# Attention matrix built transposed and left unnormalized in an eight-core graph network kernel

## The chip, the cores and the metric

The kernel runs on all 8 cores of one Trainium2 chip. The 128 graphs are split evenly: each core gets 16 graphs, as 8 pairs, and the weights whole. No core talks to another. The metric is the device time in microseconds (us) of the slowest core. Each core has TensorE (PE, matrix products into eight PSUM banks), VectorE (DVE), ScalarE (ACT), GpSimd (POOL, which works on SBUF alone here) and SyncE (SP, which issues the DMAs), each with a queue of its own that runs in the order of the program, tied to the others by semaphores.

## The reference

Four graph layers over x (128 graphs, 128 nodes, 256 features) with residuals and layer norms between. What matters here is the last one, a three-hop attention layer (shortened; X is the normalized output of layer 3):

```python
def _L3_gnn_ref(X, A, Wv, bv, aw, ab, Wk, bk):
    Xw = X @ Wv + bv
    sj = Xw @ aw[:d, 0]
    si = Xw @ aw[d:, 0]
    e = leaky_relu(sj[:, None, :] + si[:, :, None] + ab[0], negative_slope=0.2)
    alpha_matrix = A * exp(e)
    transition = alpha_matrix / (sum(alpha_matrix, axis=-1, keepdims=True) + 1e-12)
    H, Xk = 0, X
    for k in range(3):
        H = H + Xk @ Wk[k] + bk[k]
        Xk = transition @ Xk
    return relu(H)
...
out = _layernorm(x3 + _L3_gnn_ref(x3, adj, ...))
```

The kernel computes the hops from the far end: T is the transition matrix, and H = X Wk0 + T (X Wk1 + T (X Wk2)) plus the three rows of bk (each row of T sums to one, so a bias may pass through a hop).

## The kernel before

Work goes by pairs of graphs, t = 0 to 7. A step is named by task and pair (hop_one:3). Five long strings (PE_ORDER, DVE_ORDER, ACT_ORDER, POOL_ORDER, SP_ORDER) hold the whole order of each engine's steps, each written out by a planner that ran beforehand; `run` walks a string and emits the steps. A word of PE_ORDER also names the step's PSUM bank (hop_one:3@4). UNIT_ORDER does the same for SBUF buffers. A step waits for the semaphores of its producers and, through `take` and `free`, for the last readers of its bank or buffer.

Products in the layers are made in three parts, since each operand is split into a rounded value (hi) and the rest (lo): `three` (lines 720 to 724) issues hi x hi, hi x lo and lo x hi. So one product with 256 rows of weights by 256 columns is six matmuls of 128x256 (`by_weights`), one with a graph's 128x128 matrix is three (`over_edges`). ScalarE makes hi (a copy with rounding) and VectorE or GpSimd makes lo (a subtraction).

The hop stage of a pair before the change:
- flip_x3, round_x3T, split_x3T: x3 transposed on TensorE and split.
- hop_two_a, hop_two_b: X Wk2 and two columns of scores, one bank per graph; bias_scores, round_xw2, split_xw2 read them.
- spread_scores: the column of one score, spread over a row by a transpose on TensorE. sum_edges (leaky relu with the other score as bias) and exp_edges on ScalarE.
- weigh_edges: VectorE times adjacency, with the row sum (line 1389); invert_rows: reciprocal; norm_rows: ScalarE scales the rows.
- flip_edges: two transposes on TensorE (line 949); round_edgesT, split_edgesT.
- hop_one: X Wk1 + T (X Wk2) in one bank, 18 matmuls; round_hop, split_hop.
- hop_zero: a bias product (line 967), X Wk0 and T (hop one), 20 matmuls in one bank. sum_out (line 1419) takes relu and adds x3, stats_out and moments_out follow, root_out on GpSimd, make_out on ScalarE, store.

The last pair goes graph by graph: zero_a and zero_b (ten matmuls each, the first one the bias, line 977), sum_a and sum_b, root_a and root_b, make_a and make_b on VectorE, store_a and store_b.

```python
def three(dst, rows, columns, start, stop):
    pe.matmul(dst, rows[0], columns[0], start=start, stop=False)
    pe.matmul(dst, rows[0], columns[1], start=False, stop=False)
    return pe.matmul(dst, rows[1], columns[0], start=False, stop=stop)
```

## Time and profile before

| | us |
|---|---|
| median of 3 runs (lowest to highest) | 212.52 (212.36 to 213.32) |
| the profiled execution | 213.9 |
| its span on the slowest core (core 5) | 212.1 |
| spans of the other cores | 209.4 to 211.0 |

| engine | busy us in the span | share |
|---|---|---|
| TensorE | 199.6 | 94% |
| VectorE | 152.8 | 72% |
| ScalarE | 145.1 | 68% |
| GpSimd | 123.5 | 58% |

How to read the views: "busy" is the time in which an engine's instructions run; a matmul's span covers its way through the array, so matmuls overlap and the distance between two starts is what one costs in line. A wait is idle time of an engine together with the instruction that ended it. The chain that ended last is followed back from the last instruction; 91% of it lies on TensorE.

### The profile page before, as it was taken

The page shows a single profiled execution, that of the slowest core. Times are in us where ns is not written, and L with a number is a line of the kernel's source. Part 1 is how long each engine was busy: PE and PEld are TensorE (multiplying, and loading weights), DVE is VectorE, ACT ScalarE, POOL GpSimd, SP SyncE. Part 2 cuts the span into 40 slices and gives each one's busy share as a digit, 9 for nine tenths or more (in the row PEclk, how much of TensorE's full clock was granted, in tenths as well). Part 3 has the DMA queues.
Part 4 walks back from the last instruction along what each step waited for, and adds up shares of the span by engine and source line. Part 5 has one row for each costly group of instructions (what it writes and reads, how often), then busy time and mean ns, then how long its engine had stood idle before and what let it go on. Part 6 is the DMA issues. An engine that isn't in the chain of part 4 may idle for free.

```text
span 212.1 us, 4755 instructions; the slowest of 8 cores (209.4 to 212.1 us)
## 1 busy us (share of the span) xinstructions
PE 199.6 (94%) x1536; PEld 192.2 (91%) x1536; DVE 152.8 (72%) x518; ACT 145.1 (68%) x330; POOL 123.5 (58%) x233
## 2 busy tenths in 40 slices
PE   4399999999999999999999999999999999999980
PEld 4299999999899997999898999899999999999980
DVE  1225688658539576999799999996997883695472
ACT  4448889998984587767647494983479886554332
POOL 3175989999899999365546546945384020031343
PEclk9959999999999999999999999999999999999996
DMA  5999876327320000000000000000000011002113
GB/s 119 257 244 336 223 216 169 105 59 258 112 72 5 0 2 3 0 0 3 2 0 5 0 0 0 5 25 5 11 14 3 25 53 51 28 3 99 49 53 148
DMA packets 10261, 14.62 MB, mean 69 GB/s; under 512 B 1398, under 2 KB 5884, under 8 KB 10236
## 3 DMA queue, kind: packets, MB, share of 16 engines
q1 hardware_dynamic: 10236, 14.31, 22.8%
q8 instruction: 13, 0.21, 0.4%
q14 instruction: 12, 0.10, 0.2%
HBM read 12.21 MB, written 2.10 MB: 67 GB/s over the span
## 4 chain that ended last, share of the span: by engine, by line
PE 91%; DMA 4%; DVE 1%; POOL 1%; issue 0%; SPq 0%; POOLq 0%; ACT 0%
PE bank L722 24%; PE bank L723 24%; PE bank L724 24%; DMA xT_in<-in_nodes_t 4%; PE bank L742 3%; PE bank L838 3%; PE bank L879 3%; PE bank L898 3%; PE bank L869 2%; PE bank L949 1%; PE bank L942 1%; PE bank L752 1%; PE bank L967 1%; PE bank L761 0%; PE bank L772 0%
## 5 line engine op out<-in xcount | busy, mean ns | idle before, releaser
L722 PE MATMUL bank<-w_hi,units_split 128*128 128x256 f32 (+1 forms) x160 | 51.4, 321 | 3.1 <-DVE units_split L1412 3.1
L723 PE MATMUL bank<-w_lo,units_split 128*128 128x256 f32 (+1 forms) x160 | 49.8, 311 | 0.0
L724 PE MATMUL bank<-w_hi,units_split 128*128 128x256 f32 (+1 forms) x160 | 49.8, 311 | 0.0
L1239 DVE TENSOR_TENSOR units_split<-bank,units_split 128x512 fp32r<-128x512 f32 x40 | 26.8, 682 | 12.4 <-ACT units_split L1040 9.8
L722 PEld LDWEIGHTS bank<-w_hi,units_split 128*128 128x128 f32 x160 | 31.4, 196 | 4.4 <-issue 3.3
L724 PEld LDWEIGHTS bank<-w_hi,units_split 128*128 128x128 f32 x160 | 31.3, 195 | 1.4
L723 PEld LDWEIGHTS bank<-w_lo,units_split 128*128 128x128 f32 x160 | 31.3, 196 | 1.1
L656 POOL TENSOR_TENSOR mean_minus<-moments,minus_one 128x2 f32<-128x2 f32 x31 | 6.1, 198 | 41.1 <-DVE moments L1262 41.0
L1050 ACT ACTIVATE units_middle<-units_middle,offset,rstd 128x256 f32<-128x256 f32 x48 | 26.1, 595 | 5.5 <-POOL offset L661 5.3
L1040 ACT ACTIVATE units_split<-bank 128x512 fp32r<-128x512 f32 x40 | 23.6, 599 | 8.6 <-PE bank L724 6.9
L658 POOL TENSOR_TENSOR rstd<-variance_eps,minus_half 128x2 f32<-128x2 f32 x39 | 27.1, 694 | 3.1
L1254 DVE BATCH_NORM_STATS2 stats<-units_middle 128x6 f32<-128x256 f32 x48 | 17.6, 412 | 2.0 <-POOL units_middle L682 1.8
L722 PE MATMUL bank<-units_split,units_split_half 128*128 128x256 f32 x64 | 18.5, 289 | 0.0
L722 PE MATMUL bank<-wk_hi,units_split 128*128 128x256 f32 x64 | 18.1, 283 | 0.0
L724 PE MATMUL bank<-wk_hi,units_split 128*128 128x256 f32 x64 | 18.1, 282 | 0.0
L723 PE MATMUL bank<-units_split,units_split_half 128*128 128x256 f32 x64 | 18.0, 282 | 0.0
L723 PE MATMUL bank<-wk_lo,units_split 128*128 128x256 f32 x64 | 18.0, 281 | 0.0
L724 PE MATMUL bank<-units_split,units_split_half 128*128 128x256 f32 x64 | 18.0, 281 | 0.0
L634 POOL TENSOR_TENSOR units_split<-units_middle,units_split 128x512 fp32r<-128x512 f32 x8 | 10.4, 1306 | 6.7 <-ACT units_split L1059 6.5
L1349 DVE SCALAR_TENSOR_TENSOR units_wide<-bank,dn_col,b_all 128x512 f32<-128x512 f32 x16 | 11.6, 742 | 2.0 <-PE bank L724 2.0
L1050 ACT ACTIVATE y_out<-y_out,offset,rstd 128x256 f32<-128x256 f32 x14 | 7.6, 597 | 7.8 <-POOL offset L661 7.8
L1126 ACT ACTIVATE units_split<-bank 128x512 fp32r<-128x512 f32 x16 | 9.0, 594 | 5.4 <-PE bank L898 5.3
(165 smaller groups left out, 613.5 us busy)
## 6 DMA issues: line engine op xcount, KB each, us to landing
xT_in<-in_nodes_t SPq DMA_DIRECT2D x8, 256.0 KB, 8.1
x_in<-in_nodes SPq DMA_DIRECT2D x8, 256.0 KB, 3.8
out<-y_out SPq DMA_DIRECT2D x7, 256.0 KB, 2.0
adjT_in<-in_nodes_t SPq DMA_DIRECT2D x8, 128.0 KB, 7.7
adj_in<-in_nodes_t SPq DMA_DIRECT2D x8, 128.0 KB, 6.2
masks_in<-in_nodes SPq DMA_DIRECT2D x8, 128.0 KB, 4.0
units_wide<-in_w SPq DMA_DIRECT2D x2, 512.0 KB, 4.0
adj_c<-in_nodes_t SPq DMA_DIRECT2D x8, 128.0 KB, 2.3
```

Of the source, the lines that this page charges most:

```text
L634: pool.tensor_tensor(flat(of(lo, t)), flat(of(full, t)), flat(of(hi, t)).bitcast(F32), ALU.subtract).then_inc(S[task], 1)
L658: last = pool.tensor_tensor(rstd[:, norm, t.pair], variance_eps[:, norm, t.pair], minus_half[:], ALU.pow)
L722: pe.matmul(dst, rows[0], columns[0], start=start, stop=False)
L723: pe.matmul(dst, rows[0], columns[1], start=False, stop=False)
L724: return pe.matmul(dst, rows[1], columns[0], start=False, stop=stop)
L742: last = pe.transpose(bank[:, at:at + P], src[:, b, c * P:(c + 1) * P], ident[:, :])
L1040: act.activation(as_row(of(dst, t)), bank_of(source, t)[:, 0:width], ACT.Copy)\
L1050: last = act.activation(x, x, ACT.Identity, bias=offset[:, norm, t.pair, b:b + 1], scale=rstd[:, norm, t.pair, b:b + 1])
L1126: act.activation(flat(of(hT_hi[b], t)), bank_of(source, t)[:, :], ACT.Copy).then_inc(S[task], 1)
L1239: dve.tensor_tensor(as_row(of(lo, t)), bank_of(source, t)[:, 0:width], as_row(of(hi, t)).bitcast(F32), ALU.subtract)\
L1254: last = dve.bn_stats(stats[:, norm, t.pair, b], of(NORMED[norm], t)[:, b])
L1349: dve.scalar_tensor_tensor(of(hidden, t)[:, b], bank_of(product, t)[:, :], dn_col[:, t.pair, b:b + 1], b1_all[:], ALU.mult, ALU.add).then_ ...
```

## The change

The attention is built transposed from the start: spread_scores spreads the other score, sum_edges takes the first one as bias, and adj_c is loaded transposed, so that edge holds the transposed matrix. Its rows are not normalized. weigh_edges is a plain product on GpSimd, round_edges (ScalarE) and lower_edges (GpSimd) split it; norm_rows, flip_edges and split_edgesT are gone.

The split of X Wk2 (xw2) gets two more columns, ones in hi and zeros in lo, in a buffer of its own with three slots. gather_one_a and gather_one_b multiply by the unnormalized matrix, 258 columns each in a bank of its own; column 256 is the row sum. hop_one and hop_zero are X Wk1 and X Wk0 alone, with no wait for the attention. copy_one (ScalarE) copies hop_one out of its bank, invert_rows takes the row sums from the gathers, sum_one (VectorE) scales and adds, round_hop and lower_hop (GpSimd) split the result. gather_zero is the last hop's product; bias_zero adds the summed biases (bias_all, made once by make_bias and copy_bias) to hop_zero; sum_out scales, adds, takes relu and adds x3. For the last pair zero_a and zero_b are the gathers alone.

All order strings are new, over the whole program. Counting words, PE_ORDER loses flip_edges and gains gather_one_a, gather_one_b, gather_zero and make_bias. At the start the first loads now come as load_adjT:0, load_xT:0, load_wb:0, load_wa:0, before as load_wa:0, load_adjT:0, load_xT:0, load_wb:0, and the first product is neighbors:0 where it was self:0. The other tables of buffers change with it; wait counts of some steps become ranks in the order. The diff also adds steps that no order uses (BY_BLOCKS is empty); they are left out here.

```diff
 PE_ORDER = """
-    mixer:0@0 self:0@1 neighbors:0@2 mixer:1@3 neighbors:1@4 self:1@5 aggregate:0@6 aggregate:1@7 neighbors:2@0 mixer:2@2
+    mixer:0@0 neighbors:0@1 self:0@2 aggregate:0@3 neighbors:1@4 neighbors:2@5 neighbors:3@6 aggregate:1@7 aggregate:2@0
...
+    gather_one_b:7@6 gather_one_a:7@3 hop_zero:6@1 gather_zero:6@4 hop_zero:7@0 zero_a:7@7 zero_b:7@5"""
...
             def load_adj_c(t):
                 free_slot(sp, adj_c, t, "weigh_edges")
-                sp.dma_start(flat(slot(adj_c, t)), nodes_t[t.pair][:, ADJ:ADJ + PAIR * N]).then_inc(adj_c_loaded[t.pair % len(adj_c_loaded)], 16)
+                sp.dma_start(flat(slot(adj_c, t)), nodes_t[t.pair][:, ADJT:ADJT + PAIR * N]).then_inc(adj_c_loaded[t.pair % len(adj_c_loaded)], 16)
...
+            def weigh_edges(t):
+                landed(pool, adj_c_loaded, t)
+                pool.wait_ge(S["exp_edges"], t.done())
+                pool.tensor_tensor(flat(of(edge, t)), flat(of(edge, t)), flat(slot(adj_c, t)), ALU.mult).then_inc(S["weigh_edges"], 1)
+
+            def lower_edges(t):
+                pool.wait_ge(S["round_edgesT"], t.done())
+                pool.tensor_tensor(flat(of(edgesT_lo, t)), flat(of(edge, t)), flat(of(edgesT_hi, t)).bitcast(F32), ALU.subtract)\
+                    .then_inc(S["lower_edges"], 1)
+
+            def lower_hop(t):
+                pool.wait_ge(S["round_hop"], t.done())
+                pool.tensor_tensor(flat(of(hop_lo, t)), flat(of(hop_whole, t)), flat(of(hop_hi, t)).bitcast(F32), ALU.subtract)\
+                    .then_inc(S["lower_hop"], 1)
...
+            def make_bias(t):
+                bank = take(t, "make_bias")
+                pe.wait_ge(S["split_bias"], count("split_bias", 0))
+                pe.matmul(bank[:, 0:F], bias_pick[:], bias_rows[:], start=True, stop=True).then_inc(S["make_bias"], 1)
...
-            def flip_edges(t):
-                bank = take(t, "flip_edges")
-                pe.wait_ge(S["norm_rows"], t.done())
-                for b in range(PAIR):
-                    last = pe.transpose(bank[:, b * P:(b + 1) * P], of(transition, t)[:, b], ident[:, :])
-                last.then_inc(S["flip_edges"], 1)
+            def gather_one(b, task):
+                def go(t):
+                    bank = take(t, task)
+                    pe.wait_ge(S["lower_edges"], t.done())
+                    pe.wait_ge(S["split_xw2"], t.done())
+                    three(bank[:, 0:F + 2], (of(edgesT_hi, t)[:, b], of(edgesT_lo, t)[:, b]), (of(xw2_hi, t)[:, b], of(xw2_lo, t)[:, b]),
+                          True, True).then_inc(S[task], 1)
+                return go
 
             def hop_one(t):
...
-                pe.wait_ge(S["split_edgesT"], t.done())
-                pe.wait_ge(S["split_xw2"], t.done())
-                for b in range(PAIR):
-                    by_weights(bank, t, b, x3T_hi, x3T_lo, wk_hi, wk_lo, FC, stop=False)
-                    last = over_edges(bank, t, b, edgesT_hi, edgesT_lo, xw2_hi, xw2_lo, start=False)
+                wait_split("x3", t)
+                for b in range(PAIR):
+                    last = by_weights(bank, t, b, x3T_hi, x3T_lo, wk_hi, wk_lo, FC)
                 last.then_inc(S["hop_one"], 1)
+
+            def gather_zero(t):
+                bank = take(t, "gather_zero")
+                pe.wait_ge(S["lower_hop"], t.done())
+                for b in range(PAIR):
+                    last = over_edges(bank, t, b, edgesT_hi, edgesT_lo, hop_hi, hop_lo)
+                last.then_inc(S["gather_zero"], 1)
 
             def hop_zero(t):
...
-                pe.wait_ge(S["split_hop"], t.done())
-                pe.wait_ge(S["split_bias"], count("split_bias", 0))
-                for b in range(PAIR):
-                    pe.matmul(halves(bank)[:, b], bias_pick[:], bias_rows[:], start=True, stop=False)
-                    by_weights(bank, t, b, x3T_hi, x3T_lo, wk_hi, wk_lo, 0, start=False, stop=False)
-                    last = over_edges(bank, t, b, edgesT_hi, edgesT_lo, hop_hi, hop_lo, start=False)
+                wait_split("x3", t)
+                for b in range(PAIR):
+                    last = by_weights(bank, t, b, x3T_hi, x3T_lo, wk_hi, wk_lo, 0)
...
+            def copy_one(t):
+                act.wait_ge(S["hop_one"], t.done())
+                free(act, "hop_whole", t)
+                act.activation(flat(of(hop_whole, t)), bank_of("hop_one", t)[:, :], ACT.Copy).then_inc(S["copy_one"], 1)
...
             def invert_rows(t):
-                dve.wait_ge(S["weigh_edges"], t.done())
+                dve.wait_ge(S["gather_one_a"], count("gather_one_a", t.pair))
+                dve.wait_ge(S["gather_one_b"], count("gather_one_b", t.pair))
+                dve.tensor_scalar(row_sum[:, t.pair, 0:1], bank_of("gather_one_a", t)[:, F:F + 1], EPS_EDGES, None, ALU.add)
+                next_step(dve.tensor_scalar(row_sum[:, t.pair, 1:2], bank_of("gather_one_b", t)[:, F:F + 1], EPS_EDGES, None, ALU.add))
                 dve.reciprocal(row_inv[:, t.pair], row_sum[:, t.pair]).then_inc(S["invert_rows"], 1)
 
+            def sum_one(t):
+                dve.wait_ge(S["invert_rows"], t.done())
+                dve.wait_ge(S["copy_one"], t.done())
+                for b, gathered in enumerate(("gather_one_a", "gather_one_b")):
+                    hop = of(hop_whole, t)[:, b]
+                    last = dve.scalar_tensor_tensor(hop, bank_of(gathered, t)[:, 0:F], row_inv[:, t.pair, b:b + 1], hop, ALU.mult, ALU.add)
+                last.then_inc(S["sum_one"], 1)
...
+            def bias_zero(t):
...
+                dve.tensor_tensor(of(y_out, t), halves(bank_of("hop_zero", t)), bias_all[:].unsqueeze(1).broadcast_to([P, PAIR, F]), ALU.add)\
+                    .then_inc(S["bias_zero"], 1)
+
+            def sum_out(t):
+                dve.wait_ge(S["gather_zero"], count("gather_zero", t.pair))
+                dve.wait_ge(S["bias_zero"], t.done())
+                for b in range(PAIR):
+                    y = of(y_out, t)[:, b]
+                    last = dve.scalar_tensor_tensor(y, halves(bank_of("gather_zero", t))[:, b], row_inv[:, t.pair, b:b + 1], y, ALU.mult, ALU.add)
+                next_step(last)
+                dve.scalar_tensor_tensor(flat(of(y_out, t)), flat(of(y_out, t)), 0.0, flat(of(x3, t)), ALU.max, ALU.add).then_inc(S["sum_out"], 1)
+
             def sum_graph(b, task, product):
...
                     y = of(y_out, t)[:, b]
-                    next_step(dve.scalar_tensor_tensor(y, bank_of(product, t)[:, 0:F], 0.0, of(x3, t)[:, b], ALU.max, ALU.add))
+                    next_step(dve.scalar_tensor_tensor(y, bank_of(product, t)[:, 0:F], row_inv[:, t.pair, b:b + 1], y, ALU.mult, ALU.add))
+                    next_step(dve.scalar_tensor_tensor(y, y, 0.0, of(x3, t)[:, b], ALU.max, ALU.add))
```

Two places in the new order. The first is VectorE's end, in the row before the change (L1403 to L1405 are one graph of pair 7, L1419 to L1262 the sum and the statistics of pair 6, L1278 a normalization):

```order
L1403 SCALAR_TENSOR_TENSOR y_out<-bank,units_middle 128x256
L1404 BN_STATS stats<-y_out 128x6
L1405 BN_AGGR moments<-stats 128x2
L1262 BN_AGGR moments<-stats 128x2 x2
L1419 SCALAR_TENSOR_TENSOR y_out<-bank,units_middle 128x512
L1254 BN_STATS stats<-y_out 128x6 x2
L1262 BN_AGGR moments<-stats 128x2 x2
L1278 TENSOR_SCALAR y_out<-y_out,moments,rstd 128x256
L1403 SCALAR_TENSOR_TENSOR y_out<-bank,units_middle 128x256
L1404 BN_STATS stats<-y_out 128x6
L1405 BN_AGGR moments<-stats 128x2
L1278 TENSOR_SCALAR y_out<-y_out,moments,rstd 128x256
```

And VectorE's end after it (L1536 is bias_zero, L1553 to L1556 one graph of pair 7, L1397 the two normalizations):

```order
L1373 BN_STATS stats<-y_out 128x6 x2
L1536 TENSOR_TENSOR y_out<-bank,bias_all 128x512
L1381 BN_AGGR moments<-stats 128x2 x2
L1553 SCALAR_TENSOR_TENSOR y_out<-bank,row_inv,y_out 128x256
L1554 SCALAR_TENSOR_TENSOR y_out<-y_out,units_middle 128x256
L1555 BN_STATS stats<-y_out 128x6
L1556 BN_AGGR moments<-stats 128x2
L1553 SCALAR_TENSOR_TENSOR y_out<-bank,row_inv,y_out 128x256
L1554 SCALAR_TENSOR_TENSOR y_out<-y_out,units_middle 128x256
L1555 BN_STATS stats<-y_out 128x6
L1556 BN_AGGR moments<-stats 128x2
L1397 TENSOR_SCALAR y_out<-y_out,moments,rstd 128x256 x2
```

One graph of pair 7 stood ahead of pair 6's sum; now both stand last, each with one instruction more.

The second place is GpSimd's queue in the last third of the hop stage. Before, it held the roots of the statistics alone:

```order
L673 TENSOR_TENSOR variance_eps<-moments,eps_col 128x1
L674 TENSOR_TENSOR rstd<-variance_eps,minus_half 128x1
L656 TENSOR_TENSOR mean_minus<-moments,minus_one 128x2
L657 TENSOR_TENSOR variance_eps<-moments,eps_col 128x2
L658 TENSOR_TENSOR rstd<-variance_eps,minus_half 128x2
L661 TENSOR_TENSOR offset<-mean_minus,rstd 128x2
```

After it, with weigh_edges (L704), lower_edges (L708) and lower_hop (L713) of pairs 6 and 7 between the roots:

```order
L704 TENSOR_TENSOR units_narrow<-units_narrow,adj_c 128x256
L708 TENSOR_TENSOR units_split_half<-units_narrow,units_split_half 128x256
L704 TENSOR_TENSOR units_narrow<-units_narrow,adj_c 128x256
L708 TENSOR_TENSOR units_split_half<-units_narrow,units_split_half 128x256
L735 TENSOR_TENSOR mean_minus<-moments,minus_one 128x2
L736 TENSOR_TENSOR variance_eps<-moments,eps_col 128x2
L737 TENSOR_TENSOR rstd<-variance_eps,minus_half 128x2
L740 TENSOR_TENSOR offset<-mean_minus,rstd 128x2
L713 TENSOR_TENSOR units_split<-units_middle,units_split 128x512 x2
L735 TENSOR_TENSOR mean_minus<-moments,minus_one 128x2
```

The root of pair 4 stands ahead of lower_hop of pairs 6 and 7, which TensorE's last gathers wait for.

## Rows read from the trace of the kernel before

**Rows 1.** The page: busy time by engine, then busy tenths in 40 slices.

```profile
PE 199.6 (94%) x1536; PEld 192.2 (91%) x1536; DVE 152.8 (72%) x518; ACT 145.1 (68%) x330; POOL 123.5 (58%) x233
...
DVE  1225688658539576999799999996997883695472
...
PEclk9959999999999999999999999999999999999996
```

**Rows 2.** Waits of TensorE on core 5: releaser, us in total, times, longest.

```profile
PE bank L722 <- DVE units_split L1412: 3.1, 1, 3.1
```

**Rows 3.** Timeline at the start, core 5: start us, us, engine, line, operation, [idle before].

```profile
10.16 0.62 ACT L999 ACTIVATE w_hi<-units_middle 128x512 fp32r<-128x512 f32 x1
...
10.62 0.55 PE L722 MATMUL bank<-w_hi,units_split 128*128 128x256 f32 x1 [3.12 <-DVE units_split L1412]
```

**Rows 4.** The chain that ended last, in order of time: start us, us, what.

```profile
1.63 7.62 DMA xT_in<-in_nodes_t
...
184.64 0.44 PE bank L949 x4
```

**Rows 5.** Timeline of the end, core 5, TensorE and VectorE.

```profile
196.32 0.28 PE L967 MATMUL bank<-bias_rows,bias_pick 128*128 128x256 f32 x1
...
202.66 0.41 DVE L1403 SCALAR_TENSOR_TENSOR y_out<-bank,units_middle 128x256 f32<-128x256 f32 x1
...
204.63 0.28 PE L977 MATMUL bank<-bias_rows,bias_pick 128*128 128x256 f32 x1
...
206.80 0.42 DVE L1403 SCALAR_TENSOR_TENSOR y_out<-bank,units_middle 128x256 f32<-128x256 f32 x1
...
207.25 0.43 DVE L1404 BATCH_NORM_STATS2 stats<-y_out 128x6 f32<-128x256 f32 x1
...
208.94 0.41 DVE L1278 TENSOR_SCALAR y_out<-y_out,moments,rstd 128x256 f32<-128x256 f32 x1 [1.04 <-POOL rstd L674]
```

**Rows 6.** TensorE's groups by line and form: count, busy us, mean ns, idle before.

```profile
L967 PE MATMUL bank<-bias_rows,bias_pick 128*128 128x256 f32 x14 | 4.2, 298 | 0.0
...
L949 PE MATMUL bank<-ident,units_narrow 128*128 128x128 f32 x16 | 2.9, 272 | 0.0
...
L977 PE MATMUL bank<-bias_rows,bias_pick 128*128 128x256 f32 x2 | 0.6, 281 | 0.0
```

**Rows 7.** Timeline, core 5: VectorE and GpSimd instructions with two SBUF operands.

```profile
4.61 0.69 DVE L1197 TENSOR_TENSOR w_lo<-units_middle,w_hi 128x512 fp32r<-128x512 f32 x1 [4.61 <-ACT w_hi L999]
...
4.96 0.93 POOL L628 TENSOR_TENSOR units_split_half<-adjT_in,units_split_half 128x256 fp32r<-128x256 f32 x1 [2.33 <-ACT units_split_half L1033]
...
13.34 0.73 POOL L628 TENSOR_TENSOR units_split_half<-adjT_in,units_split_half 128x256 fp32r<-128x256 f32 x1
...
56.22 0.73 POOL L628 TENSOR_TENSOR units_split_half<-adjT_in,units_split_half 128x256 fp32r<-128x256 f32 x1
...
56.38 0.85 DVE L1221 TENSOR_TENSOR bias_rows<-bk_in,bias_rows 3x256 fp32r<-3x256 f32 x1
```

**Rows 8.** Timeline of TensorE on core 6: its first product.

```profile
8.73 0.55 PE L722 MATMUL bank<-w_hi,units_split 128*128 128x256 f32 x1
```

**Rows 9.** The page, costliest groups: a ScalarE rounding, a GpSimd step.

```profile
L1040 ACT ACTIVATE units_split<-bank 128x512 fp32r<-128x512 f32 x40 | 23.6, 599 | 8.6 <-PE bank L724 6.9
...
L634 POOL TENSOR_TENSOR units_split<-units_middle,units_split 128x512 fp32r<-128x512 f32 x8 | 10.4, 1306 | 6.7 <-ACT units_split L1059 6.5
```

**Rows 10.** VectorE's groups by line and form, 130 to 213 us: mean ns.

```profile
L1239 DVE TENSOR_TENSOR units_split<-bank,units_split 128x512 fp32r<-128x512 f32 x15 | 10.1, 682 | 3.5 <-ACT units_split L1040 3.3
...
L1254 DVE BATCH_NORM_STATS2 stats<-y_out 128x6 f32<-128x256 f32 x14 | 5.3, 417 | 0.2
L1419 DVE SCALAR_TENSOR_TENSOR y_out<-bank,units_middle 128x512 f32<-128x512 f32 x7 | 4.8, 688 | 4.1 <-PE bank L724 4.1
...
L1367 DVE SCALAR_TENSOR_TENSOR units_middle<-bank,dn_col,units_middle 128x256 f32<-128x256 f32 x10 | 4.3, 473 | 0.0
...
L1262 DVE BATCH_NORM_AGGREGATE moments<-stats 128x2 f32<-128x6 f32 x28 | 3.2, 160 | 0.2
```

More of the change, by code:

```diff
@@ L178 @@
     hidden_b="scale_b", flip_h_a="split_h_a", flip_h_b="split_h_b", project="scale_projected", convolve="sum_x3",
-    flip_x3="split_x3T", hop_two_a="split_xw2", hop_two_b="split_xw2", spread_scores="sum_edges", flip_edges="split_edgesT",
-    hop_one="split_hop", hop_zero="sum_out", zero_a="sum_a", zero_b="sum_b", make_g="split_g", make_mean="center_w2", make_scores="copy_scores")
+    flip_x3="split_x3T", hop_two_a="split_xw2", hop_two_b="split_xw2", spread_scores="sum_edges", gather_one_a="sum_one", gather_one_b="sum_one",
+    hop_one="copy_one", hop_zero="bias_zero", gather_zero="sum_out", make_bias="copy_bias", zero_a="sum_a", zero_b="sum_b", make_g="split_g", make_mean="center_w2", make_scores="copy_scores")
 READERS = dict(
@@ L364, in unit @@
         def unit(name, shape, at=0):
-            size, dims = SIZE[name], "abc"[:len(shape)]
+            size, dims = SIZE[name], "abcd"[:len(shape)]
             length = 1
@@ L450, in graph_layers @@
         zeroed = sem("zeroed")
+        sent, fetched = ({name: [sem(f"{name}_{what}{i}") for i in range(2)] for name in BY_BLOCKS if BY_BLOCKS[name]} for what in ("sent", "fetched"))
+        scratch = {name: nc.dram_tensor(f"{name}_turned", [max(1, len(pairs)), P, PAIR, FC, 4, 32], F32, kind="Internal").ap()
+                   for name, pairs in BY_BLOCKS.items()}
         def by_slot(name, buffer):
@@ L1071, in copy_x1T @@
             def copy_x1T(t):
-                act.wait_ge(S["flip_x1"], t.done())
+                act.wait_ge(S["flip_x1"], count("flip_x1", t.pair))
                 free(act, "x1T_whole", t)
@@ L1288, in reduce_w @@
                 dve.wait_ge(S["weigh"], t.done())
-                dve.wait_ge(S["mask_adj"], t.done())
+                dve.wait_ge(S["mask_adj"], count("mask_adj", t.pair))
                 for b in range(PAIR):
@@ L1441, in _ @@
                 split_x3T=lower("split_x3T", "flip_x3", ("round_x3T",), x3T_hi, x3T_lo),
-                bias_scores=bias_scores, weigh_edges=weigh_edges, invert_rows=invert_rows, split_xw2=split_xw2,
-                split_edgesT=lower("split_edgesT", "flip_edges", ("round_edgesT",), edgesT_hi, edgesT_lo, PAIR * N),
-                split_hop=lower("split_hop", "hop_one", ("round_hop",), hop_hi, hop_lo), sum_out=sum_out,
+                bias_scores=bias_scores, invert_rows=invert_rows, split_xw2=split_xw2,
+                sum_one=sum_one, copy_bias=copy_bias, bias_zero=bias_zero, sum_out=sum_out,
                 stats_out=statistics("out", N_OUT, "sum_out"), moments_out=moments_of("out", N_OUT)))
```

440 lines of the change are left out of this document (254 added, 186 removed).

## The prediction

> **What bounds the kernel now.** Three views, in this order. First the page's busy shares: TensorE is busy for 199.6 of 212.1 us, VectorE for 152.8 [rows 1]. Then the waits of TensorE: one long wait, 3.1 us for the first product's operand [rows 2], and nothing of that size behind it. So between 10.62 us, where the first product starts [rows 3], and its last product TensorE sets the pace, and each matmul taken off it shortens the run, as long as every other engine keeps up. Third, the two ends, where TensorE doesn't set it. At the start it waits for the third transfer, xT_in, that takes 7.62 us [rows 4]; then its granted clock is the lower of its two levels for about a slice (the 5 in PEclk, [rows 1]). At the end the bias matmul that opens zero_b starts at 204.63; ten matmuls of that product take 1.19, so TensorE is through at 205.82. VectorE takes up zero_b at 206.80 and finishes its last row block at 208.94 + 0.41 = 209.35, 3.53 behind TensorE [rows 5]; the last store and its landing fill the span to 212.1. VectorE's busy digits are 9 over much of the middle and 5 to 8 in the end [rows 1], so it has room in the last stage, but not much.
>
> **What the change takes off TensorE.** The transposes of the attention: 8 pairs x 2 = 16 instructions [rows 6]. Their duration of 272 ns is pipelined; what one costs in line is the chain's 0.44 us for four, 0.11 each [rows 4]: 1.78 us. The bias products: 14 in hop_zero and 2 in zero_a and zero_b, against one in make_bias: 15 fewer. From the bias matmul at 196.32 to the one at 204.63 lie seven blocks of ten matmuls [rows 5]: 8.31 / 70 = 0.1187 each, so 1.78 us. The row sum adds two columns in 258 to 48 matmuls: under 0.05 us. Sum on TensorE: -3.5 us.
>
> **The start.** adjT and xT are now the first two transfers, 384 KB as wa and adjT were, and wb is the third, of 256 KB as xT was. The first product (neighbors instead of self) waits for wb, one rounding on ScalarE (0.62) and one split on VectorE (0.69, L1197's row of the same shape) [rows 3, 7]. Before, xT landed at 9.25 and the first product started at 10.62: 1.37 later; now 9.25 + 1.31 + handoffs. I take 0. Bounds: if wb lands only where ACT could take it before (10.16), 0.9 later; if it lands as early as on core 6, where the first product started at 8.73, 1.9 sooner [rows 3, 8]. The wait ahead of the first product stays, so the stretch at the lower clock should stay too.
>
> **The steps put on VectorE and GpSimd.** Per pair VectorE loses the weighing of the edges, split_edgesT and split_hop, and gets two row-sum adds ahead of the reciprocal, sum_one (2 of 256), bias_zero (512), and in sum_out two products of 256 ahead of the old one of 512. GpSimd gets two steps of 256 and one of 512 (0.73 and 1.31 [rows 7, 9]), about 2.8 us a pair in a stage where it had little to do. ScalarE loses norm_rows and gets copy_one (0.60 [rows 9]): nearly even, and covered.
>
> Between two hops PE has work to cover the chains. Pair 6: from gather_one_a to gather_zero lie 36 matmuls, 4.3 us; the chain (reciprocal 0.4, moments 0.15, sum_one 0.9, rounding 0.6, GpSimd 1.3, handoffs and TensorE's drain 0.4) is 3.75. The slack of half a microsecond is thin, but it is there, and I take 0 for it; bounds 0 and 2 us over the eight pairs.
>
> **The end is where the gain is given back.** After hop_two_b of pair 7, TensorE has 102 matmuls and two transposes left, 12.35 us. VectorE has from the same point, by the means of [rows 10] less 0.08 where the next instruction starts early: 1.25 until split_xw2 may start (an estimate: TensorE's drain 0.2, bias_scores 0.2, two roundings 0.7, handoffs) and 0.66 for it; bias_zero four times 0.62; sum_out three times 1.52 (0.79 + 0.12 wait + 0.61); statistics three times 0.67 and moments three times 0.15; invert_rows twice 0.37; sum_one twice 0.79. That is 13.75, and with 0.15 of short waits for TensorE's products 13.9. So VectorE takes up sum_b 1.5 us after TensorE's last product would be through; before it was 206.80 - 205.82 = 0.98 [rows 5]. And then both graphs of pair 7 lie behind that point, where before sum_a was already done from 202.66 on [rows 5]: sum_b (0.45 + 0.42 + 0.47 to the aggregation) 1.34, sum_a 1.52 with its aggregation, the root 1.04 and make_a 0.41: 4.4 us, against 2.55 before (206.80 to 209.35). So the lag behind TensorE grows from 3.53 to 5.9: +2.4 us. From split_xw2 on VectorE never waits in this walk, so a wait of TensorE for zero_a (some 0.8) costs nothing more.
>
> **VectorE and GpSimd in each other's way.** VectorE's bias split L1221, three partitions of 256, took 0.85: it started at 56.38 while GpSimd's step of 0.73 ran from 56.22 to 56.95, and ended at 57.23, 0.28 after that. GpSimd's step took 0.93 at 4.96, beside VectorE's L1197, and 0.73 at 13.34, beside none [rows 7]. Each read two operands from SBUF. New in the hop stage: the second half of sum_out and of sum_b and sum_a reads y_out and x3, both in SBUF, and GpSimd now runs there. In the walk sum_out of pair 5 meets lower_hop of pair 6 (0 to 1.2 us, by which starts first), sum_out of pair 6 meets lower_hop of pair 7 (0.4), sum_b and sum_a meet roots (up to 0.69 and 0.55). Bounds 0.4 and 2.8; I take 1.2, near the middle, since the first meeting is a toss-up.
>
> The Trainium skill, "SBUF — State Buffer", section "SBUF: two separate sides", says that a VectorE instruction with two SBUF inputs and a GpSimd instruction that reads SBUF hold one port pair as an exclusive lock, and that the one that starts second waits for the whole of the first. The trace agrees here in both directions [rows 7]. By that rule alone the meeting of pair 5 costs its full 1.2 us or pushes lower_hop back by 0.6.
>
> **Sum.** -3.5 + 0 + 2.4 + 1.2 = +0.1 us against the profiled 213.9 us (span 212.1 and 1.8 around it). The profiled execution is 1.4 above the median of 212.52, so the forecast is **212.6 us**: no change. What a measurement of this kernel can tell from no change is about 0.5%, 1.06 us: under 211.46 counts as faster, over 213.58 as slower.
>
> **Rivals.**
> Faster: VectorE's tail costs its work alone, as GpSimd's steps fall into its gaps: -3.5 + 2.4 = -1.1, 211.4 us; and with a start 1.1 sooner on the slowest core, 210.3. For it: before, TensorE was kept fed for 195 us with hardly a wait [rows 2], so this order may be as close. Against it: VectorE has no gap in the last 17 us of the walk in which such a step could fall. Chance 0.34.
> Slower: every meeting costs its whole, 2.8 us in the tail: -3.5 + 2.4 + 2.8 = +1.7, 214.2 us. The place is sum_out's last instruction, the price up to 1.3 us for a GpSimd step of 512 [rows 9]; it decides from 2.2 us in all (213.6). For it: the delays in [rows 7]. Against it: many of the meetings are near misses in the walk. Chance 0.28.
> The change doesn't give TensorE its time: gather_one waits for lower_edges, or gather_zero for lower_hop, which stand behind roots in GpSimd's queue, and the 3.5 us come back as idle time ahead of gather_zero. With the tail as walked that would be up to 2.0 of the 3.5: 214.6. It stands within the slower case, at its upper end.
>
> **How the numbers follow.** No change has 0.38, with its own range of 211.5 to 213.5; faster 0.34, slower 0.28. Eight in ten takes in the faster case with the earlier start (210.3) and the slower case with a little of the third rival: 210.3 to 214.8.
>
> **What would show it.** TensorE's instruction count should fall by 31 (16 transposes, 15 bias products), and its last product should come some 3.5 us sooner, or the waits name lower_edges or lower_hop ahead of gather_one or gather_zero. From TensorE's last product to VectorE's last normalization there should be about 6 to 7 us, not 3.5. L1546 and L1554 should show instances well over 0.7 and 0.42 us where a GpSimd step runs beside them; if none does, the 1.2 us fall away. The first product should start between 9.3 and 10.7 on every core. The prediction is wrong if TensorE's waits in the middle grow past 1 us, or if the tail stays at 3.5.

## The result and the profile after

The changed kernel takes 210.78 us (210.57 to 210.91), the kernel before 212.51 beside it: ratio 0.9903, 95% interval 0.9880 to 0.9925. It is faster by 1.73 us. The forecast was 212.6, no change; the time lies inside the range (210.3 to 214.8), but the case that came was the first rival, faster.

The page of the changed kernel, on its slowest core (core 7, span 208.8, execution 210.57), answers to [rows 1]:

```profile
PE 195.8 (94%) x1505; PEld 188.9 (90%) x1505; DVE 160.4 (77%) x527; ACT 146.5 (70%) x322; POOL 146.8 (70%) x259
...
DVE  1527467887558599985899789986599995998994
...
PEclk9999999999999999999999999999999999999995
```

TensorE has 31 instructions fewer, as counted. VectorE gained 7.6 us of work and GpSimd 23, and the last six of VectorE's digits are now 998994, before 695472. The waits of TensorE on core 7 (columns as in [rows 2]):

```profile
PE bank L791 <- POOL ident L649: 2.7, 1, 2.7
PE bank L806 <- DVE w_lo L1320: 2.3, 1, 2.3
PE bank L806 <- POOL units_split L713: 0.2, 1, 0.2
```

The first stands ahead of the warm-up matmuls, the second ahead of the first product. Between there and the end this view has one wait of TensorE, 0.2 us for lower_hop (L713), ahead of zero_a; the distances between starts show 0.57 us lost at two places, both below. The end of core 7 answers to [rows 5]; first VectorE, then TensorE:

```profile
195.32 0.69 DVE L1546 SCALAR_TENSOR_TENSOR y_out<-y_out,units_middle 128x512 f32<-128x512 f32 x1
...
199.46 0.98 DVE L1546 SCALAR_TENSOR_TENSOR y_out<-y_out,units_middle 128x512 f32<-128x512 f32 x1
...
201.92 0.48 DVE L1553 SCALAR_TENSOR_TENSOR y_out<-bank,row_inv,y_out 128x256 f32<-128x256 f32 x1
202.44 0.43 DVE L1554 SCALAR_TENSOR_TENSOR y_out<-y_out,units_middle 128x256 f32<-128x256 f32 x1
...
203.97 0.42 DVE L1554 SCALAR_TENSOR_TENSOR y_out<-y_out,units_middle 128x256 f32<-128x256 f32 x1
...
206.08 0.41 DVE L1397 TENSOR_SCALAR y_out<-y_out,moments,rstd 128x256 f32<-128x256 f32 x1 [0.71 <-POOL rstd L753]
```

```profile
197.12 0.28 PE L808 MATMUL bank<-wk_hi,units_split 128*128 128x256 f32 x1
197.46 0.36 PE L806 MATMUL bank<-units_split,units_split_half 128*128 128x256 f32 x1
...
199.57 0.28 PE L808 MATMUL bank<-wk_hi,units_split 128*128 128x256 f32 x1
200.04 0.36 PE L806 MATMUL bank<-units_split,units_split_half 128*128 128x256 f32 x1 [0.19 <-POOL units_split L713]
...
200.71 0.28 PE L808 MATMUL bank<-units_split,units_split_half 128*128 128x256 f32 x1
```

TensorE is through at 200.71 + 0.12 = 200.83, VectorE takes up sum_b at 201.92 and ends its last normalization at 206.49: a lag of 5.66 us on every core, 3.53 before. The two matmuls that open gather_zero:6 (197.46) and zero_a (200.04) start 0.34 and 0.47 behind the one ahead of them, where 0.12 is usual: stalls of 0.22 and 0.35, as lower_hop:6 ends at 197.32 and lower_hop:7 at 199.90. The kernel before has no such stall in its last 10 us.

Since the cores differ at the start, TensorE's time from its first product to its last is best compared between cores that did as many matmuls at the lower clock (the 256-column matmuls that start 0.21 us apart and not 0.12). Before, core 4 had 20 of them and took 193.99 us; after, cores 0, 1 and 4 had 17 or 18 and took 190.15: 3.85 less. With 27 of them (core 5 before, core 7 after) it is 195.20 and 191.22: 3.98 less. By the granted clock the cores compared spent equally long on products at the lower clock, within 0.2 us. So the change has these parts: TensorE -3.85, lag +2.13, the stretch behind the last normalization 2.75 to 2.3 (the last store), -0.4, and the first product, in the middle of the cores, 9.32 to 9.61, +0.3. That is -1.8, and the medians differ by 1.73. The slowest cores of the two profiled executions (5 before, 7 after) differ by more: -3.98, +2.13, -0.47 and, in the first product, -1.01 (10.62 to 9.61), 3.3 in all. The profiled execution of before started its first product late on that core and is 1.4 above its median, so those 1.01 us are not the change's.

One run each of e8 and e12 (226.8 and 226.7 us) and one of the kernel before (235.0) had cores of one die at a lower granted clock (0.81 to 0.89), and all medians and ratios below leave them out.

### The profile page after: what moved, and what is told of

Read it like the earlier page. It is cut to its first block, busy times and chain, and to the rows that moved or that the text cites. A ratio compares the mean times of both kernels' runs of the same rounds, so it can differ in the third digit from the quotient of the medians.

```text
span 208.8 us, 4768 instructions; the slowest of 8 cores (206.5 to 208.8 us)
## 1 busy us (share of the span) xinstructions
PE 195.8 (94%) x1505; PEld 188.9 (90%) x1505; DVE 160.4 (77%) x527; ACT 146.5 (70%) x322; POOL 146.8 (70%) x259
## 4 chain that ended last, share of the span: by engine, by line
PE 91%; DVE 5%; POOL 1%; issue 1%; ACT 1%; POOLq 0%
PE bank L806 24%; PE bank L808 23%; PE bank L807 23%; PE bank L927 4%; PE bank L968 3%; PE bank L826 3%; PE bank L987 3%; PE bank L958 2%; PE bank L791 2%; PE bank L1037 1%; PE bank L836 1%; DVE y_out L1536 1%; DVE stats L1373 1%; DVE y_out L1546 0%; DVE y_out L1553 0%
## 5 line engine op out<-in xcount | busy, mean ns | idle before, releaser
L1358 DVE TENSOR_TENSOR units_split<-bank,units_split 128x512 fp32r<-128x512 f32 x32 | 21.7, 684 | 7.1 <-ACT units_split L1138 6.7
L1172 ACT ACTIVATE units_split<-units_middle 128x512 fp32r<-128x512 f32 x16 | 10.1, 631 | 7.9 <-DVE units_middle L1485 5.6
L713 POOL TENSOR_TENSOR units_split<-units_middle,units_split 128x512 fp32r<-128x512 f32 x8 | 10.4, 1304 | 7.3 <-ACT units_split L1172 7.2
L691 POOL TENSOR_TENSOR units_split_half<-units_narrow,units_split_half 128x256 fp32r<-128x256 f32 x8 | 5.9, 738 | 13.1 <-ACT units_split_half L1172 13.1
L806 PE MATMUL bank<-units_split,units_split_half 128*128 128x256 f32 x48 | 14.3, 299 | 0.2 <-POOL units_split L713 0.2
L767 POOL TENSOR_TENSOR units_middle<-units_middle,b_all 128x512 f32<-128x512 f32 x8 | 10.2, 1289 | 5.8 <-ACT units_middle L1228 5.8
L735 POOL TENSOR_TENSOR mean_minus<-moments,minus_one 128x2 f32<-128x2 f32 x31 | 6.5, 211 | 10.7 <-DVE moments L1381 10.5
L1138 ACT ACTIVATE units_split<-bank 128x512 fp32r<-128x512 f32 x16 | 9.5, 597 | 6.4 <-PE bank L968 3.8
L808 PE MATMUL bank<-units_split,units_split_half 128*128 128x256 f32 x48 | 13.7, 285 | 0.0
L807 PE MATMUL bank<-units_split,units_split_half 128*128 128x256 f32 x48 | 13.7, 284 | 0.0
```

Source lines behind the costliest of these rows:

```text
L713: pool.tensor_tensor(flat(of(hop_lo, t)), flat(of(hop_whole, t)), flat(of(hop_hi, t)).bitcast(F32), ALU.subtract)\
L767: pool.tensor_tensor(of(x2_twice, t), of(x2_twice, t), b2_all[:].unsqueeze(1).broadcast_to([P, PAIR, F]), ALU.add)\
L1138: act.activation(as_row(of(dst, t)), bank_of(source, t)[:, 0:width], ACT.Copy)\
L1172: act.activation(flat(of(hi, t)), flat(of(full, t)), ACT.Copy).then_inc(S[task], 1)
L1358: dve.tensor_tensor(as_row(of(lo, t)), bank_of(source, t)[:, 0:width], as_row(of(hi, t)).bitcast(F32), ALU.subtract)\
```

## Experiments

Times are medians beside a kernel before that ran on the same chip; it took 212.5 to 213.3, so ratios are compared; e1 to e4 had no changed kernel beside them. An interval is about 0.3% (0.6 us) to either side: smaller effects are read from the profile. "TensorE" is the time from first to last product on cores with 17 to 20 matmuls at the lower clock (e3: 22, e4 and e12: the cores that start late), "lag" runs from its last product to the last normalization.

| kernel | us (before) | ratio, 95% interval | TensorE | lag |
|---|---|---|---|---|
| before | | 1 | 193.99 | 3.53 |
| changed | 210.78 (212.51) | 0.9903 (0.9880 to 0.9925) | 190.15 | 5.66 |
| e5, changed again | 210.87 (213.13) | 0.9891 (0.9862 to 0.9920) | 190.13 | 5.66 |
| e9, changed, third | 210.63 (212.69) | 0.9886 (0.9858 to 0.9915) | 190.14 | 5.66 |
| e1, sums in PSUM | 210.23 (213.31) | 0.9851 (0.9822 to 0.9879) | 190.00 | 5.41 |
| e2, bias products back | 212.06 (213.31) | 0.9937 (0.9913 to 0.9960) | 191.40 | 5.66 |
| e3, before without them | 211.54 (213.31) | 0.9906 (0.9880 to 0.9933) | 192.61 | 3.65 |
| e4, weights first | 209.40 (213.31) | 0.9833 (0.9790 to 0.9877) | 190.1 | 5.66 |
| e6, copy on ScalarE | 210.74 (213.13) | 0.9892 (0.9863 to 0.9920) | 190.53 | 5.13 |
| e7, and graph a first | 210.53 (213.13) | 0.9875 (0.9849 to 0.9900) | 190.8 | 5.13 |
| e8, e1 + e4 + e7 | 209.97 (213.13) | 0.9858 (0.9828 to 0.9888) | 190.45 | 4.87 |
| e10, transposes back | 213.06 (212.69) | 1.0021 (0.9999 to 1.0044) | 191.95 | 5.66 |
| e11, no second step | 209.82 (212.69) | 0.9861 (0.9830 to 0.9891) | 190.11 | 4.69 |
| e12, e1 + e4 | 209.87 (212.69) | 0.9845 (0.9806 to 0.9885) | 190.0 | 5.41 |

**e1: do VectorE and GpSimd cost each other time?**

```diff
-    last = dve.scalar_tensor_tensor(y, halves(bank_of("gather_zero", t))[:, b], row_inv[:, t.pair, b:b + 1], y, ALU.mult, ALU.add)
+    summed = halves(bank_of("gather_zero", t))[:, b]
+    last = dve.scalar_tensor_tensor(summed, summed, row_inv[:, t.pair, b:b + 1], y, ALU.mult, ALU.add)
 next_step(last)
-dve.scalar_tensor_tensor(flat(of(y_out, t)), flat(of(y_out, t)), 0.0, flat(of(x3, t)), ALU.max, ALU.add)
+dve.scalar_tensor_tensor(flat(of(y_out, t)), bank_of("gather_zero", t)[:, :], 0.0, flat(of(x3, t)), ALU.max, ALU.add)
```

> The changed kernel with the first half of sum_out and of sum_b and sum_a written back into the PSUM bank, so that no VectorE instruction there reads two operands from SBUF; the result is the same. Theory A (VectorE's own work sets the end, and meetings with GpSimd cost it 0.24 us at one sum_out and 0.29 us at the last one, the second alone on the path): 0.3 us less at the end, about 210.5 against 210.8, and every L1546 instance at 0.69 us. Theory B (the prediction's: meetings cost 1.2 us on the path): 209.6. Theory C (TensorE sets the end): no change, 210.8.

The instances of sum_out's last instruction and of GpSimd's offset (L740) on core 0, minimum, median and maximum in ns; first the changed kernel, then e1:

```profile
L1546 DVE SCALAR_TENSOR_TENSOR y_out<-y_out,units_middle x7: 691/692/976, 163.0 to 198.4; 128x512 f32<-128x512 f32 x7
...
L740 POOL TENSOR_TENSOR offset<-mean_minus,rstd x10: 194/196/689, 155.5 to 202.4; 128x2 f32<-128x2 f32 x10
```

```profile
L1547 DVE SCALAR_TENSOR_TENSOR y_out<-bank,units_middle x7: 691/691/692, 163.0 to 198.2; 128x512 f32<-128x512 f32 x7
...
L740 POOL TENSOR_TENSOR offset<-mean_minus,rstd x10: 194/195/196, 155.4 to 201.7; 128x2 f32<-128x2 f32 x10
```

With one SBUF operand every instance takes the same time, and GpSimd's long offset is gone too. The lag falls by 0.25 us: theory A, and the prediction's 1.2 falls. The ratio is lower by 0.35 to 0.5% than the changed kernel's, more than the profile accounts for, but its interval reaches those of e5 and e9. In the changed kernel's trace two of the nine instances are longer, by 0.24 and 0.29, and only the last one stands where nothing behind it hides it (behind the first VectorE waits 0.7 us at 188.94). GpSimd around three of the meetings, core 7 of the changed kernel:

```profile
195.38 0.69 POOL L740 TENSOR_TENSOR offset<-mean_minus,rstd 128x2 f32<-128x2 f32 x1
...
198.60 1.30 POOL L713 TENSOR_TENSOR units_split<-units_middle,units_split 128x512 fp32r<-128x512 f32 x1 [1.28 <-ACT units_split L1172]
199.85 0.64 POOL L735 TENSOR_TENSOR mean_minus<-moments,minus_one 128x2 f32<-128x2 f32 x1
...
203.91 0.55 POOL L753 TENSOR_TENSOR rstd<-variance_eps,minus_half 128x1 f32<-128x1 f32 x1
```

At 195.32 VectorE started first, took its 0.69, and GpSimd's offset ran 0.69 and not 0.19. At 199.46 lower_hop had started first: VectorE took 0.98, and GpSimd's next step then 0.64 and not 0.19. The Trainium skill, "SBUF — State Buffer", section "SBUF: two separate sides", says that the one that starts first keeps the shared port pair for its whole instruction. At these two meetings the trace agrees on who waits, though at 199.46 it shows 0.29 lost where 0.44 of lower_hop was left. At a third it doesn't: L753, the root of graph b, ran from 203.91 to 204.46, and L1554 of graph a, which reads two SBUF operands and started second at 203.97, still took its 0.42. All eight cores of the eight runs that have this meeting show the same, so the measurement decides: the order of the starts alone doesn't give the price.

The delay of GpSimd's offset at 195.38 has a trace of its own. lower_hop:6 follows it without a gap, so it came 0.5 us later, and gather_zero:6 found the stall of 0.22. In e1 that stall is gone, but TensorE then loses 0.63 and not 0.35 ahead of zero_a, where it waits for lower_hop:7 (core 0):

```profile
198.73 0.35 PE L806 MATMUL bank<-units_split,units_split_half 128*128 128x256 f32 x1 [0.47 <-POOL units_split L713]
```

So this delay cost nothing at the end: the chain over sum_one:7 and lower_hop:7 sets TensorE's last product either way.

**e2 and e3: what a bias product is worth, after and before.** In e2 two products per pair go back ahead of X Wk0; in e3 the kernel before loses its 16.

```diff
 # e2, hop_zero
+pe.matmul(halves(bank)[:, b], bias_pick[:], bias_rows[:], start=True, stop=False)
-last = by_weights(bank, t, b, x3T_hi, x3T_lo, wk_hi, wk_lo, 0)
+last = by_weights(bank, t, b, x3T_hi, x3T_lo, wk_hi, wk_lo, 0, start=False)
```

> The changed kernel with the two bias products per pair put back ahead of X Wk0 in hop_zero, 16 matmuls of 0.119 us, 1.9 us in all; the sums still add the bias, so it counts twice in the output. Theory A (from the last pair's X Wk2 on, VectorE's work sets the end): only the 8 products of pairs 0 to 3 come ahead of that point, 0.95 us; the other 8 fall into the time that VectorE already runs behind TensorE, so about 1.0 us more, 211.8, and the lag from TensorE's last product to the last normalization shrinks from 5.66 to about 4.8 us. Theory C (TensorE sets the end): 1.9 us more, 212.7, lag still 5.66.

> The kernel before with its 16 bias products left out (the output then lacks the bias), and nothing else changed: 1.9 us of TensorE's time gone, with VectorE's work as it was. If a matmul taken off TensorE shortens the run by its time in line, as the prediction's first step has it: 1.9 us less, 210.6 against 212.5, with the lag behind TensorE's last product still 3.5 us. If VectorE already set the end before the change, part of it comes back as a longer lag: 1 us less or under, 211.5 or more.

e3: 1.77 us less (1.4 to 2.6 by the interval), lag 3.65: the 1.9 of the prediction's first step and not the 1 or under of its rival. TensorE's time fell by 1.38 in the table and by 1.87 between the cores that ran longest at the lower clock (5 before, 7 in e3), and the lag grew by 0.12. e2 fits neither theory. By its ratio it costs 0.7 to 1.1 us, theory A's size, but TensorE's time grew by 1.26 and the lag, which was to shrink, didn't move. VectorE shows where one part went (core 0):

```profile
193.32 0.16 DVE L1517 TENSOR_SCALAR row_sum<-bank 128x1 f32<-128x1 f32 x1 [0.39 <-PE bank L808]
```

This is invert_rows of pair 6, which in the changed kernel starts without a wait: up to here TensorE sets the pace, and 12 of the 16 products come ahead of it (theory A counted 8). The other four fall into the two stalls ahead of gather_zero:6 and zero_a: in e2 the first is gone and of the second 0.15 is left. The lag stays because TensorE's last product is itself held by VectorE's sum_one:7, over round_hop and lower_hop. So "TensorE's last product" is no free mark here: both engines end one common chain.

**e10: the transposes.** Two more transposes per pair in spread_scores, into an unused half of its bank.

```diff
 for b in range(PAIR):
+    pe.transpose(bank[:, (PAIR + b) * P:(PAIR + b + 1) * P], ident[:, :], ident[:, :])
+for b in range(PAIR):
     last = pe.transpose(bank[:, b * P:(b + 1) * P], scores[:, t.pair, b, 1:2].to_broadcast([P, P]), ident[:, :])
```

> The changed kernel with two transposes per pair of the identity (16 in all, 0.11 us each, 1.78 us) put back into spread_scores, in the half of its bank that nobody reads; the result is the same. All 16 come ahead of the last pairs' gathers, so nothing behind can hide them: if TensorE's time up to gather_one of pair 6 sets when VectorE's last stretch starts, 1.6 to 1.8 us more, ratio to the kernel before about 0.997. If VectorE had set the end all along and TensorE had slack, under 1 us more.

TensorE's time grew by 1.81 us (1.78 expected) with the lag unchanged: the first reading holds. The median rose by 2.4 against e9 beside it, the ratio by 1.35%, which is more; the intervals of the two ratios just leave room for 1.8.

**e11: the second step of the two last sums.** L1554 is left out of sum_graph.

> The changed kernel without the second instruction of sum_b and sum_a (L1554); the last pair's output then lacks relu and residual. Two instructions of 0.46 us, start to start, leave VectorE's last stretch: if the last stretch is VectorE's work in a row, as the prediction walked it, the lag falls from 5.66 to about 4.74 us and the time by 0.9 us. If GpSimd's roots stand between them and set the pace, by less than 0.5.

The lag falls by 0.97 us, the median by 0.8 against e9. Core 0:

```profile
201.24 0.48 DVE L1553 SCALAR_TENSOR_TENSOR y_out<-bank,row_inv,y_out 128x256 f32<-128x256 f32 x1
201.75 0.43 DVE L1554 BATCH_NORM_STATS2 stats<-y_out 128x6 f32<-128x256 f32 x1
202.22 0.18 DVE L1555 BATCH_NORM_AGGREGATE moments<-stats 128x2 f32<-128x6 f32 x1
202.31 0.46 DVE L1553 SCALAR_TENSOR_TENSOR y_out<-bank,row_inv,y_out 128x256 f32<-128x256 f32 x1
```

The statistics follow the first step at once and all else moves up: the end is VectorE's work in a row, as walked.

**e6 and e7: take work off VectorE's last stretch.** For pairs 5 and 7 ScalarE copies hop_zero out and TensorE adds the bias; e7 also takes graph a ahead of b.

```diff
-    split_xw2:6 bias_scores:7 split_xw2:7 bias_zero:4 sum_out:4 bias_zero:5 stats_out:4 invert_rows:6 moments_out:4
-    sum_one:6 sum_out:5 invert_rows:7 stats_out:5 sum_one:7 bias_zero:6 moments_out:5 sum_out:6 stats_out:6 bias_zero:7
+    split_xw2:6 bias_scores:7 split_xw2:7 bias_zero:4 sum_out:4 stats_out:4 invert_rows:6 moments_out:4
+    sum_one:6 sum_out:5 stats_out:5 invert_rows:7 sum_one:7 bias_zero:6 moments_out:5 sum_out:6 stats_out:6
...
+def copy_zero(t):
+    act.wait_ge(S["hop_zero"], t.done())
+    act.activation(of(y_out, t), halves(bank_of("hop_zero", t)), ACT.Copy).then_inc(S["copy_zero"], 1)
```

> The changed kernel with bias_zero of pairs 5 and 7 taken from VectorE: a copy on ScalarE brings hop_zero to SBUF, and two bias products per pair on TensorE (4 x 0.119 = 0.48 us) add the bias; stats_out of pair 5 moves ahead of the last invert_rows. The result is the same. Theory A (VectorE works without a wait for the last 16 us and sets the end): VectorE loses 2 x 0.59 us, TensorE gains 0.48, the end comes 0.5 us sooner, and lag falls from 5.66 to about 4.5 to 4.9 us. Theory C (TensorE sets the end): 0.5 us later.

> As e6, and the last two graphs in the order in which TensorE finishes them: sum_a, root_a, make_a and store_a ahead of those of graph b. Theory A: once VectorE is through with pair 6 before TensorE's last product ends, it can take zero_a 0.36 us ahead of zero_b: 0.3 us less than e6, 0.8 less than the changed kernel. If VectorE still arrives after both products, the order makes no difference: as e6.

e6 missed: the lag fell by 0.53, but TensorE's time rose by 0.4, and the ratio is that of e5 beside it (0.9892, 0.9891). VectorE on core 2:

```profile
191.98 0.16 DVE L1527 TENSOR_SCALAR row_sum<-bank 128x1 f32<-128x1 f32 x1 [0.60 <-PE bank L810]
...
200.42 0.45 DVE L1569 SCALAR_TENSOR_TENSOR y_out<-bank,row_inv,y_out 128x256 f32<-128x256 f32 x1
```

One of the two savings (0.59) became a wait of 0.60 for TensorE at invert_rows:6. VectorE had no wait there in the changed kernel, but no time to spare behind TensorE either. In e7 the order of the graphs made no difference to the lag (5.13 in both): VectorE still arrives after both products are done, as above at 200.42, where TensorE is through at 199.81.

**e4: the start.** The chain ahead of the first product in the changed kernel, core 7:

```profile
6.27 1.07 PE L958 MATMUL bank<-units_inc,units_narrow 128*128 128x129 f32 x4
...
7.37 0.39 ACT L1222 ACTIVATE units_narrow<-bank 128x256 f32<-128x256 f32 x1 [2.04 <-PE bank L958]
...
7.79 0.42 ACT L1172 ACTIVATE units_split_half<-units_narrow 128x256 fp32r<-128x256 f32 x1
8.11 1.13 ACT L1097 ACTIVATE w_hi<-units_middle 128x512 fp32r<-128x512 f32 x2
...
8.76 0.79 DVE L1320 TENSOR_TENSOR w_lo<-units_middle,w_hi 128x512 fp32r<-128x512 f32 x1 [0.42 <-ACT w_hi L1097]
...
9.61 0.58 PE L806 MATMUL bank<-w_hi,units_split 128*128 128x256 f32 x1 [2.27 <-DVE w_lo L1320]
```

The rounding of wb (L1097) stands in ScalarE's queue behind two steps on the first mixer product (L958), which TensorE reaches behind its warm-up matmuls. On six of the eight cores it follows these steps without a gap, as here; on cores 2 and 6 it waits for wb to land. e4 moves it ahead of them:

```diff
-    round_first_a:0 copy_mixer:0 round_mixer:0 round_wb:0 round_wa:0
+    round_first_a:0 round_wb:0 copy_mixer:0 round_mixer:0 round_wa:0
-    split_first_a:0 make_dn:0 split_wb:0
+    split_first_a:0 split_wb:0 make_dn:0
```

> The changed kernel with ScalarE's round_wb and VectorE's split_wb moved ahead of the two steps on the first mixer product (copy_mixer, round_mixer; make_dn). If ScalarE's order holds back the first product (on five cores the first mixer product ends behind the warm-up matmuls and the rounding of wb stands behind it): first product at 7.4 to 8.8 us instead of 9.6 on those cores, unchanged at 9.4 and 10.0 on the two where wb lands late; the time then falls by 0.3 to 1.0 us as the slowest core decides. If the third transfer holds it back, as the prediction had it: no first product earlier by more than 0.3, time unchanged at 210.8.

The rounding and the first product on core 6 of e4, then the rounding on core 1:

```profile
5.32 0.61 ACT L1097 ACTIVATE w_hi<-units_middle 128x512 fp32r<-128x512 f32 x1
...
6.98 0.56 PE L806 MATMUL bank<-w_hi,units_split 128*128 128x256 f32 x1
```

```profile
8.12 0.63 ACT L1097 ACTIVATE w_hi<-units_middle 128x512 fp32r<-128x512 f32 x1 [1.31 <-DMA units_middle<-in_w]
```

On four cores the first product starts at 6.98 or 6.99 and those cores end about 2 us sooner. On cores 1 and 7 wb lands only at 8.1, and they start at 9.5 as before. The slowest core decides, and that is core 1: its last normalization ends at 205.35, and the changed kernel's cores with as many matmuls at the lower clock (0, 1 and 4) end theirs at 205.40 to 205.44. So this profile shows nothing gained on the core that counts; the changed kernel's core 7 ends at 206.49, but with 27 matmuls at the lower clock. The ratio is 0.9833 against 0.9886 to 0.9903: lower, by 1.1 to 1.5 us, but its interval reaches those of e5 and e9.

**e5, e8, e9 and e12: the changed kernel again, and the parts together.**

> The changed kernel itself, unaltered, so that the three runs beside it have it on the same chip. Its ratio to the kernel before should come out near 0.990 again, and its lag from TensorE's last product to the last normalization at 5.66 us on every core.

> The changed kernel itself once more, beside the three runs that follow: ratio to the kernel before 0.989 to 0.990, lag 5.66 us, first product at 9.6 us on most cores.

> e1 (sums in PSUM), e4 (weights first at the start) and e7 together; the result is the same. If the three act at different places (start, meetings, VectorE's last steps) they add: 0.3 + 0.8 at the end and 0.7 to 1.5 at the start, 1.8 to 2.6 us less than the changed kernel, ratio to the kernel before near 0.98. If the tail is then TensorE's, e1's part falls away: 1.5 to 2.3 less.

> The changed kernel with e4's order at the start (weights rounded ahead of the first mixer product's copies) and e1's sums in PSUM; the result is the same. The lag should be 5.41 us as in e1. At the start the slowest core decides: cores where wb lands early start their first product at about 7, where it lands late at 9.5 to 10. If some core starts late in every run, 0.3 to 0.6 us less than the changed kernel; if late landings are rare, up to 1.5 us less.

The changed kernel repeats: 0.9891 and 0.9886. e8 and e12 show the lags of their parts (4.87, 5.41) and the early starts on half or more of the cores, but in each run some core got wb late (first product at 10.13 in e8, 9.53 in e12). Their ratios, 0.9858 and 0.9845, are below the changed kernel's by 0.3 to 0.4%, again with overlapping intervals. e8's median is 0.9 under e5's and not 1.8 to 2.6; e12's is 0.8 under e9's, between its two readings. Faster than both kernels of the case they are by their medians; by how much stays open.

## Why the prediction went wrong

The forecast was off by 1.8 us, about half of it in each of two terms: the meetings of VectorE and GpSimd, and TensorE's time. Both erred the same way; the last store (-0.4) and the start (+0.3), which the sum has at nothing, cancel.

- **VectorE and GpSimd in each other's way, taken at 1.2 us: the step that failed most.** The meetings happen, with delays like those of [rows 7], but the term summed what they could cost and not what of it lies on the last stretch. By e1 and the trace it is 0.25 to 0.3 us, under the term's own lower bound of 0.4. At the meeting of pair 5, called a toss-up, VectorE came first, and GpSimd lost 0.5 ahead of lower_hop:6, which cost nothing at the end; the meeting of pair 6 with lower_hop:7 cost 0.29 for 0.4; those of sum_b and sum_a with roots, priced at up to 0.69 and 0.55, lengthened no VectorE instruction (0.43 and 0.42). 0.9 us of the miss.
- **TensorE, taken at -3.5 us: the counted part right, the sum too small.** It fell by 3.85 with the 0.57 us of stalls at the end inside, so its work fell by 4.4: 0.9 us of the miss. The instructions counted are worth about what was said: e3 1.77 for the bias products, e10 1.81 for the transposes. The rest lies in instructions that both kernels have in the same number, which the prediction put at no change although all order strings are new. Added up from start to start on core 4 of either kernel, the transposes and 128-column products of the layers ahead of the hops take 1.1 us less and the transposes of spread_scores 0.6 less; the products of the hops take 1.35 more, the stalls among them. 0.2 is an idle stretch ahead of L838 that the trace of before shows without a releaser and that of after doesn't show. Which change of order does this was not tried and stays open.
- **The lag, taken at +2.4 us: right as it was counted.** Measured +2.13, of which 0.29 is the meeting: 1.84 by work alone. The prediction counted from where TensorE would be through without stalls. From there sum_b starts 0.57 + 1.09 = 1.66 later, 1.37 without the meeting, for 1.5; and from sum_b's start to the end it was 4.57 for 4.4 (whose terms add up to 4.31). So VectorE's walk held, and the 0.57 us that the lag lacks are in TensorE's time. e11 confirms the work in a row: one more step for each graph costs 0.97 us for both.
- **The last store, not in the sum: -0.4.** Before, SyncE issued it at 209.66, 0.31 behind the normalization's end, as its queue was busy with pair 6's store until 209.61; in the changed kernel at 206.52, 0.03 behind.
- **The start, taken at 0: the size nearly right, the reason wrong.** First products at 9.0 to 10.03 (9.3 to 10.7 forecast; one core lies outside). But on six cores not the third transfer but ScalarE's queue behind the first mixer product sets it; e4 shows both kinds of core in one run.
- **GpSimd's chains, taken at 0 with bounds of 0 and 2 us: within the bounds.** The two stalls for lower_hop are 0.57 us; there is no wait for lower_edges. The third rival, TensorE starved, did not come.

The case against the faster rival was that VectorE has no gap in its last 17 us. That was true: from 188.94 on it worked without a wait until the last root. But a GpSimd step needs no gap if it starts second and can wait itself. So the faster rival (210.3 to 211.4) had the outcome, that VectorE's tail costs little beyond its work, but not the reason: GpSimd's steps fell into no gaps of VectorE.

## What to carry to other kernels

- In all meetings with sum_out, sum_b and sum_a that cost anything, the engine that started second paid (core 7: GpSimd six times, 0.06 to 0.54 us; VectorE twice, 0.25 and 0.29); the meeting at 203.97 cost neither engine anything. Price a meeting only after walking both queues to see who pays, and whether what waits behind it has slack; the sum of all possible meetings is a bound and no forecast.
- The same instructions in another order cost TensorE another time in line: of the 4.4 us that its work fell by, some 0.9 came from no instruction taken away.
- Where two engines take turns (gather, sum, round, gather), the lag of one behind the last instruction of the other is not a cost by itself, as both ends belong to one chain. In e6 a saving on one side came back as a wait for the other; in e2 a cost on one side partly vanished in such waits.
- Summing into PSUM in place, so that the next instruction reads only one operand from SBUF, cost next to nothing here (0.47 to 0.49 us for the first into SBUF, 0.48 to 0.50 into PSUM, 0.69 for the second either way), and no instance of the second was lengthened.

## What was not expected of the hardware

In e4, e8 and e12 the cores on which TensorE goes from the first mixer product to the first product with little or no gap spend less time at the lower clock. The granted clock on core 6 of e4 (product from 6.98) and on core 0 of the changed kernel (product from 9.60, after 2.27 us idle), by stretches of 2 us:

```profile
8.00:10.00 2.00, 1.00 (x10) 0.80 (x8) 1.38 (x4) 1.45 (x4) 1.38 (x2) 1.00 0.98 307
```

```profile
10.00:12.00 2.00, 2.00 (x14) 2.00 (x14) 0.64 (x2) 0.88 (x2) 1.36 (x2) 0.66 0.93 301
12.00:14.00 2.00, 2.00 (x11) 2.00 (x11) 1.17 (x5) 1.40 (x3) 1.50 (x2) 0.50 0.87 225
```

The number ahead of the last two is the clock: 1.00 is 2.4 GHz, 0.50 is 1.2 GHz. The 14 cores of e4, e8 and e12 that start before 7.8 had 3 to 13 matmuls 0.21 us apart (a few of them, on every core, are only the first behind a transpose). Of the 24 cores of the changed kernel's three profiles, which all wait for over 2 us first, 21 had 14 to 27 and three had 4. The gap is not the whole cause: in the kernel before, core 6 had a gap of 0.14 us and 29 of them, and in e3 cores 1, 2, 5 and 6 had gaps of 0.5 to 1.6 us and 6 to 8. What decides stays open.

Each such matmul costs 0.09 us, and the three cores with 4 took 188.9 to 189.2 us from first to last product where those with 17 to 20 took 190.1 to 190.6. The early cores kept little of it: they took 189.6 to 192.3, as TensorE then waited elsewhere, on core 6 of e4 1.0 us for the second weights and 0.6 for a split operand.
